# A graph network's states turned by VectorE squares and a way through HBM, five steps between its layers, columns node first

### What is the reference?

```python
# x (64, 128, 128) float32, adj (64, 128, 128) int32, weight (3, 128, 128)
A = (adj != 0).astype(x.dtype)
h = relu(layernorm(x))                      # over the last axis, eps 1e-5
for i in range(3):
    m = einsum('bnd,de->bne', h, weight[i])
    aggr = einsum('bst,bsd->btd', A, m)     # A transposed times m, for each graph
    gi, gh = aggr @ w_ih.T + b_ih, h @ w_hh.T + b_hh
    r = sigmoid(i_r + h_r);  z = sigmoid(i_z + h_z)
    n = tanh(i_n + r * h_n)
    h = (1 - z) * n + z * h
return x + h
```

### Which lines change?

The states of layers 1 and 2 of 13 groups each, those at least five steps behind the step that made them, reach nat by a square transpose on VectorE, a write to a scratch tensor in HBM and a read back in four quadrants, in place of four PE transposes and a ScalarE copy. Six upper-layer steps keep the PE transposes. The order of the steps gives five steps between the layers of a group. Columns of the state tiles now go node first and graph second, so the four graphs of a node lie beside each other and one graph's columns are four elements apart; the scratch tensors are read in runs of 128 elements. The results go the same way to out_nat, GpSimd adds the x that is already in SBUF, and the second load of x is gone.

```diff
-    order = [(0, 0), (0, 1), (0, 2), (1, 0), (1, 1), (0, 3), (2, 0), (1, 2), (2, 1)]
-    for i in range(4, GROUPS - 2):
-        order += [(l, i - l) for l in range(L)]
+    order = [(0, 0), (0, 1), (0, 2), (1, 0), (1, 1), (0, 3), (2, 0), (1, 2)]
+    for i in range(4, GROUPS):
+        order += [(0, i), (2, i - 3), (1, i - 1)]
     F = GROUPS - 1
-    order += [(0, F - 1), (1, F - 2), (0, F), (2, F - 3), (1, F - 1), (1, F), (2, F - 2), (2, F - 1), (2, F)]
+    order += [(1, F), (2, F - 2), (2, F - 1), (2, F)]
     STEPS = len(order)
...
+    FAR = 5
...
-        return order[n][0] == 0 and order[n][1] >= TURNED
+        l, g = order[n]
+        return n - at[(l - 1, g)] >= FAR if l else g >= TURNED
...
-    STATISTICS, NORMALISE, SQUARES, TAKE = 8, 6, 4, 2
-    THIRD = {STATISTICS: 1, NORMALISE: 2, SQUARES: 3, TAKE: 4}
-    STORE_SQUARES = 4
-    FIRST = 3 * L + 2
+    STATISTICS, AGGREGATE, NORMALISE, SQUARES, HIGH_PART, LOW_PART = 8, 7, 5, 3, 2, 1
+    CLOSER = {(TURNED, STATISTICS): 1, (TURNED, AGGREGATE): 1, (TURNED, NORMALISE): 2, (TURNED, SQUARES): 3,
+              (TURNED, HIGH_PART): 4,
+              (TURNED + 1, STATISTICS): 2, (TURNED + 1, AGGREGATE): 2}
+    STORE_SQUARES, RESIDUAL = 2, 5
...
+    rows_scratch = [scratch(f"rows_scratch{p}") for p in range(2)]
+    state_scratch = {l: scratch(f"state_scratch{l}") for l in (1, 2)}
+    out_scratch = [scratch(f"out_scratch{p}") for p in range(2)]
...
+        def far_steps(s, it):
+            n = s + SQUARES
+            return [Step(n, it)] if n < STEPS and order[n][0] and by_transfer(n) else []
...
+        def graph_columns(tile, b):
+            return tile[:, :].rearrange("p (c g) -> p c g", g=PER)[:, :, b]
+        def half_columns(tile, k):
+            return tile[:, :].rearrange("p (c g) -> p c g", g=PER)[:, :, k * PER // 2:(k + 1) * PER // 2]
+        def squares(tile):
+            return tile[:, :].rearrange("p (q c g) -> p q g c", g=PER, c=SQ)
...
-            def quadrant(tile, i):
-                return tile[i * SQ:(i + 1) * SQ, :].rearrange("a (g j b) -> a g j b", j=QUADS, b=SQ)
-            def load_squares(g, p):
-                for i in range(QUADS):
-                    sp.dma_start(quadrant(x_squares[p], i), x_blocks[i][:, bass.ts(g, PER), :, :]) \
-                        .then_inc(x_squares_loaded[p], 16)
+            def quadrant(tile, q):
+                return tile[q * SQ:(q + 1) * SQ, :].rearrange("a (r c) -> a r c", r=QUADS)
+            def quadrant_columns(dram, q):
+                return dram.rearrange("(r a) (q c) -> q a r c", a=SQ, q=QUADS)[q]
+            def write_rows(g, p):
+                sp.wait_ge(relu_squares_made, g - TURNED + 1)
+                sp.dma_start(rows_scratch[p][:, :], relu_squares[:, :]).then_inc(rows_written, 16)
+            def read_rows(g, p):
+                sp.wait_ge(rows_written, 16 * (g - TURNED + 1))
+                for q in range(QUADS):
+                    sp.dma_start(quadrant(h[0][p], q), quadrant_columns(rows_scratch[p], q)).then_inc(h0_loaded[p], 16)
+            def write_state(l, g):
+                sp.wait_ge(state_squares_made[l], g + l - TURNED + 1)
+                sp.dma_start(state_scratch[l][:, :], state_squares[l][:, :]).then_inc(state_written[l], 16)
+            def read_state(l, g):
+                sp.wait_ge(state_written[l], 16 * (g + l - TURNED + 1))
+                for q in range(QUADS):
+                    sp.dma_start(quadrant(nat[l], q), quadrant_columns(state_scratch[l], q)).then_inc(nat_loaded[l], 16)
+            def write_out(g, p):
+                sp.wait_ge(out_squares_made, g + 1)
+                sp.dma_start(out_scratch[p][:, :], out_squares[p][:, :]).then_inc(out_written, 16)
+            def read_out(g, p):
+                sp.wait_ge(out_written, 16 * (g + 1))
+                for q in range(QUADS):
+                    sp.dma_start(quadrant(out_nat[p], q), quadrant_columns(out_scratch[p], q)).then_inc(out_loaded, 16)
             def store(g, p):
-                sp.wait_ge(squares_ready, g + 1)
-                for i in range(QUADS):
-                    sp.dma_start(out_blocks[i][:, bass.ts(g, PER), :, :], quadrant(x_squares[p], i)).then_inc(stored[p], 16)
-            def transfer(g, p, count):
-                sp.wait_ge(relu_squares_made, g - 2)
-                sp.dma_start(bounce[p][:, :], relu_squares[p][:, :]).then_inc(bounce_written[p], 16)
-                sp.wait_ge(bounce_written[p], 16 * count)
-                for i in range(QUADS):
-                    sp.dma_start(quadrant(h[0][p], i), bounce_by_quadrant[p][i]).then_inc(h0_loaded[p], 16)
-            def store_rows(g, p):
+                sp.wait_ge(out_ready, g + 1)
+                store_rows(g, p, stored[p])
+            def store_rows(g, p, signal):
...
-                sp.wait_ge(stored[p], 16 * QUADS * count)
-                load_squares(g, p)
...
+            def period(i, p):
+                if not isinstance(i, int):
+                    rows = out = upper = stores = middle = loads = True
+                else:
+                    rows, out, upper = i + 1 <= F, 0 <= i - 4 < F - 2, 1 <= i - 2 <= F - 2
+                    stores, middle, loads = 0 <= i - 5 < F - 2, i <= F - 1, i + 5 <= F
+                if rows:
+                    write_rows(i + 1, 1 - p)
+                if out:
+                    write_out(i - 4, p)
+                if rows:
+                    read_rows(i + 1, 1 - p)
+                if out:
+                    read_out(i - 4, p)
+                if upper:
+                    write_state(2, i - 2)
+                if stores:
+                    store(i - 5, 1 - p)
+                if upper:
+                    read_state(2, i - 2)
+                if middle:
+                    write_state(1, i)
+                if loads:
+                    load_after(i + 3, 1 - p)
+                if middle:
+                    read_state(1, i)
...
-                pool.wait_ge(h_squares_made, st.g + 1)
-                pool.wait_ge(x_squares_loaded[st.parity], 16 * QUADS * (st.pair + 1))
-                pool.tensor_tensor(x_squares[st.parity][:, :], h_squares[st.parity][:, :], x_squares[st.parity][:, :],
-                                   ALU.add).then_inc(squares_ready, 1)
+                def by_quadrant(tile):
+                    return tile.rearrange("n (g q c) -> n g q c", g=PER, q=QUADS)
+                pool.wait_ge(out_loaded, 16 * QUADS * (st.g + 1))
+                if st.g0 >= 2 or st.in_loop:
+                    pool.wait_ge(stored[st.parity], 16 * st.pair)
+                pool.tensor_tensor(by_quadrant(out_rows[st.parity][:, :]),
+                                   out_nat[st.parity][:, :].rearrange("n (q g c) -> n g q c", g=PER, q=QUADS),
+                                   by_quadrant(x_all[:, bass.ts(st.g, COLS)]), ALU.add).then_inc(out_ready, 1)
...
-                    for last in st.user():
-                        act.wait_ge(aggregated[last.l], last.g + 1)
-                    act.copy(nat[st.ring][:, :], ps_t[:, :]).then_inc(nat_done[st.l], 1)
+                    if st.g0:
+                        act.wait_ge(aggregated[st.l], st.g)
+                    act.copy(nat[st.l][:, :], ps_t[:, :]).then_inc(nat_done[st.l], 1)
...
-                dve.transpose(relu_squares[st.parity][:, :], relu_nat[st.parity][:, :]).then_inc(relu_squares_made, 1)
+                if st.in_loop or st.g0 > TURNED:
+                    dve.wait_ge(rows_written, 16 * (st.g - TURNED))
+                dve.transpose(squares(relu_squares),
+                              relu_nat[st.parity][:, :].rearrange("n (g i b) -> n i g b", g=PER, b=SQ)) \
+                    .then_inc(relu_squares_made, 1)
+            def square_state(st):
+                dve.wait_ge(h_done[st.l - 1], st.g + 1)
+                dve.wait_ge(aggregated[st.l], st.g)
+                dve.transpose(squares(state_squares[st.l]), squares(state(st.l, st))).then_inc(state_squares_made[st.l], 1)
...
-                dve.transpose(h_squares[st.parity][:, :], h[L][st.parity][:, :]).then_inc(h_squares_made, 1)
+                if st.g0 >= 2 or st.in_loop:
+                    dve.wait_ge(out_ready, st.g - 1)
+                dve.transpose(out_squares[st.parity][:, :].rearrange("p (q g c) -> p q g c", g=PER, c=SQ),
+                              squares(h[L][st.parity])).then_inc(out_squares_made, 1)
...
+                for st in first_steps(s, it, SQUARES):
+                    square_rows(st)
+                for st in far_steps(s, it):
+                    square_state(st)
+                for st in leaving(s, it, STORE_SQUARES):
+                    square_out(st)
                 for st in first_steps(s, it, STATISTICS):
                     row_statistics(st)
+                for st in first_steps(s, it, AGGREGATE):
...
-                transpose4(ps_t, src).then_inc(transposed[st.l], 1)
+                for b in range(PER):
```

(161 more changed lines are left out.)

13 lines of the change are left out of this document (4 added, 9 removed).

### What did one profiled run look like?

The page is one execution under the profiler, slowest core; times in us unless marked ns, Lnnn a source line. Parts: engine busy times, 40 slices in busy tenths (PEclk is TensorE's granted clock), DMA queues, the critical chain, the costliest instruction groups (busy, mean ns, idle before and its releaser), DMA issues.

```text
span 288.0 us, 5138 instructions
## 1 busy us (share of the span) xinstructions
PE 272.5 (95%) x1437; PEld 228.2 (79%) x1437; DVE 210.2 (73%) x463; ACT 193.1 (67%) x345; POOL 154.4 (54%) x130
## 2 busy tenths in 40 slices
PE   7885997999999999999999999999999999999991
PEld 7663885888888888888888888888888888888880
DVE  3976766497778878698787778688667675665575
ACT  3664883776857786767858676767767757656632
POOL 2543528345295757656475846556655746543530
PEclk9999997999999999999999999999999999999998
DMA  8392041403216053553716263553416065220023
GB/s 216 85 220 75 36 110 38 110 0 69 79 44 144 36 92 92 101 118 71 148 47 124 84 101 84 102 117 76 74 45 103 36 100 84 36 36 2 2 37 110
DMA packets 104740, 23.65 MB, mean 82 GB/s; under 512 B 83984, under 2 KB 103056, under 8 KB 104720
## 3 DMA queue, kind: packets, MB, share of 16 engines
q1 hardware_dynamic: 103920, 23.02, 36.8%
q10 hardware_dynamic: 800, 0.39, 0.5%
HBM read 15.80 MB, written 7.60 MB: 81 GB/s over the span
## 4 chain that ended last, share of the span: by engine, by line
PE 82%; DVE 7%; ACT 4%; issue 3%; POOL 1%; DMA 1%; DVEq 0%; ACTq 0%; POOLq 0%
PE ps_g L901 13%; PE ps_r L908 7%; PE ps_r L909 7%; PE ps_r L910 7%; PE ps_z L909 7%; PE ps_z L908 7%; PE ps_z L910 7%; PE ps_t L850 5%; PE ps_hn L908 4%; PE ps_hn L909 4%; PE ps_hn L910 4%; PE ps_in L909 3%; PE ps_in L908 3%; PE ps_in L910 3%; DMA x_all<-in_x_dram 1%
## 5 line engine op out<-in xcount | busy, mean ns | idle before, releaser
L395 POOL TENSOR_TENSOR zd<-z,zd 128x512 f32<-128x512 f32 x47 | 60.3, 1283 | 51.7 <-DVE zd L715 51.4
L702 DVE SCALAR_TENSOR_TENSOR rh<-ps_hn,bh,r 128x512 f32<-128x512 f32 x48 | 36.0, 751 | 51.3 <-ACT r L527 47.0
L401 POOL TENSOR_TENSOR h_lo<-h,h_hi 128x512 fp32r<-128x512 f32 x30 | 38.8, 1294 | 46.7 <-ACT h_hi L565 46.7
L550 ACT ACTIVATE ps_n<-rh,bi 128x512 f32<-128x512 f32 x47 | 32.5, 692 | 16.0 <-DVE rh L708 16.0
L565 ACT CAST h_hi<-h 128x512 fp32r<-128x512 f32 x30 | 18.6, 622 | 34.8 <-DVE h L721 34.7
L527 ACT ACTIVATE r<-ps_r,b_rz 128x512 f32<-128x512 f32 x48 | 32.9, 685 | 12.8 <-PE ps_r L910 12.6
L715 DVE TENSOR_TENSOR zd<-h,ps_n 128x512 f32<-128x512 f32 x46 | 31.5, 685 | 10.2 <-ACT ps_n L550 7.7
L901 PEld LDWEIGHTS ps_g<-mask_all,nat 128*128 128x128 f32 x256 | 33.2, 191 | 3.6 <-ACT nat L503 1.1
L693 DVE TENSOR_TENSOR g_lo<-ps_g,g_hi 128x512 fp32r<-128x512 f32 x48 | 33.1, 689 | 1.9 <-ACT g_hi L521 1.9
L901 PE MATMUL ps_g<-mask_all,nat 128*128 128x128 f32 (+1 forms) x256 | 34.0, 276 | 0.0
L521 ACT CAST g_hi<-ps_g 128x512 fp32r<-128x512 f32 x48 | 28.1, 586 | 7.8 <-PE ps_g L901 7.8
(11 more groups left out here) (117 smaller groups left out, 632.2 us busy)
## 6 DMA issues: line engine op xcount, KB each, us to landing
x_all<-in_x_dram SPq DMA_DIRECT2D x16, 256.0 KB, 3.1
adj_raw<-in_adj_dram SPq DMA_DIRECT2D x16, 256.0 KB, 3.4
x_squares<-in_x_dram SPq DMA_DIRECT2D x52, 64.0 KB, 2.2
bounce<-relu_squares SPq DMA_DIRECT2D x13, 256.0 KB, 2.0
h<-bounce SPq DMA_DIRECT2D x52, 64.0 KB, 2.5
out_dram<-x_squares SPq DMA_DIRECT2D x52, 64.0 KB, 1.9
out_dram<-out_rows SPq DMA_DIRECT2D x2, 256.0 KB, 2.5
out_dram<-relu_nat SPq DMA_DIRECT2D x1, 256.0 KB, 2.6
```

Of the source, the lines that this page charges most:

```text
L395: pool.tensor_tensor(zd[st.ring][:, :], z_sb[st.ring][:, :], zd[st.ring][:, :], ALU.mult) \
L401: pool.tensor_tensor(h_lo[st.l + 1][st.parity][:, :], state(st.l + 1, st)[:, :], h_hi[st.l + 1][st.parity][:, :].bitcast(f32), ALU.subtract) \
L550: act.activation(ps_n[st.n % 2][:, :], rh[st.ring][:, :], ACT.Tanh, bias=bi[:, 2:3]).then_inc(n_done[st.l], 1)
L702: dve.scalar_tensor_tensor(out=rh[st.ring][:, :], in0=ps_hn[:, :], scalar=bh[:, 2:3], in1=r_sb[st.ring][:, :], op0=ALU.add, op1=ALU.mult). ...
```

### How fast was the old version?

| | |
|---|---|
| time, median of 3 runs | 291.98 us (291.26 to 292.13) |
| profiled execution, its own time | 289.83 us |
| its span | 288.0 us |
| PE busy | 272.5 us (95%) |
| VectorE (DVE) busy | 210.2 us (73%) |
| ScalarE (ACT) busy | 193.1 us (67%) |
| GpSimd (POOL) busy | 154.4 us (54%) |
| chain of work that ended last | PE 82%, DVE 7%, ACT 4%, issue 3%, POOL 1%, DMA 1% |
| DMA | 104740 packets, 23.65 MB; 83984 packets under 512 B |
| mean granted TensorE clock | 0.991 of full |

### Faster or slower?

The edit cost 10.3% of the run time.

The changed kernel took 321.41 us, median of 4 runs (320.54 to 323.44), against 291.62 us for the kernel before in the same runs: a ratio of 1.103, 95% interval 1.097 to 1.109. It is slower by 29.8 us; the profiled execution took 321.63 us, with a span of 319.8 us.

A forecast was written before the change was run, and what follows sets the result against it. PE's instructions were taken to set the pace from 60 to 260 us. 292.0 less 10 for removed PE transposes plus 1.5 for waits gave about 283.5 us, between 277 and 293, with a chance of 0.78 for faster.

The forecast's parts named there:

- PE is the pace, without a gap: From 60 to 260 us PE is busy without a gap, so the kernel goes at the pace of PE's instructions.
- 16.6 us for three steps: PE's time for three steps: 4.2 us of products and 0.89 us of ps_g each, 0.44 us of transposes in two.
- 26 groups of PE transposes leave, some 10 us on the path: 26 of 32 upper-layer transposes leave PE, 0.44 us each, 11.4 us in all, some 10 us on the path.
- The weight loads and ps_g writes keep their time: PE's ps_g matmuls: the sum adds nothing for columns four elements apart, leaving 0.89 us a step.
- the strongest way to the other side: Spread columns in weight loads and PSUM writes double 48 ps_g groups' matmuls: 43 us more, about 324 us; slower overall had 0.16.
- The spread writes into PSUM: PSUM writes of the 48 ps_g groups, four elements apart, named with the weight loads as possibly doubling each 0.11 us matmul.
- VectorE takes 704 ns for a square transpose: VectorE takes 26 more square transposes of 704 ns, 18 us; 14.1 us in three steps still fits PE's 15.3.
- 1 to 2 us for waits: Given back for PE waits that now show, as VectorE's uneven work hands PE g_lo and frees ps_hn and ps_in.
- The transfers arrive narrowly: Two DMA transfers of 2.0 to 2.5 us plus queueing fit narrowly inside two steps of 5 us before the ps_g matmul.
- Start and end within 1 us: The kernel's start and end should stay within 1 us of before.

### Why was the prediction wrong?

The forecast was 283.5 us, faster than before, in a range of 277 to 293; measured were 321.4 us. The main cause is the spread weight load: with the states' columns node first, the 32 aggregations of layers 1 and 2 (the ps_g groups) load their weights from float32 columns that stand 16 bytes apart. Such a load took 325 ns instead of 191, the group of eight matmul passes 1.74 us instead of 0.89, on the engine that sets the pace. Put alone into the kernel before, these loads made it 25.9 us slower (316.5 against 290.6 us).

Point by point:

- *PE is the pace, without a gap.* Right for the kernel before; it is also why what a pass gets longer, 0.106 us of the load's 0.134, comes onto the time in full. The forecast's 16.6 us for three steps is a slip: its own terms (3 x 4.2 + 3 x 0.89 + 2 x 0.44) give 16.2, and the trace has 16.2. The sum does not use it.
- *26 groups of PE transposes leave, some 10 us on the path.* The groups left; with adjacent loads, adjacent transposes and an early low part (a kernel that works on some wrong columns) it was 5.5 us faster than before. The sign was right, the size half.
- *The weight loads and ps_g writes keep their time.* This is the step that failed. The sum put it at nothing; it was only named as the strongest way to the other side, "twice as long" for all 48 ps_g groups, 43 us and 324 us in all. The factor was right (1.74 / 0.89), the number of steps was not: 32 groups load the transposed states (nat), 16 load layer 0's input (relu_nat) in adjacent columns, and 32 x 0.85 = 27 us. (On top of the forecast's 283.5 the 43 us would make 326, not 324.) That 324 us lay so near the measured 321.4 us is partly luck, since the second cost below filled the difference.
- *The spread writes into PSUM.* Named as an equal suspect. They cost nothing visible: with adjacent weights and spread writes the matmul took 275 ns, as before.
- *VectorE takes 704 ns for a square transpose.* Mis-sized: 1.04 to 1.13 us, since the transposes also read or write columns four apart. On the time it counted little: with the transposes alone put back to 701 ns the kernel took 318.4 us, 3.0 us less, and its runs had the better granted clock (0.982 to 0.997 after 0.975 to 0.984); beside adjacent loads the same edit took 7.6 us off (305.4 to 297.8).
- *1 to 2 us for waits.* Mis-sized: 11.1 us of PE's 200 us were waits. Their cause was one constant, which puts GpSimd's low part of the transferred layer-0 state one slot (the program's stretch for one step) ahead of its use instead of two. There it stands behind a multiply that waits for VectorE. Two slots ahead, the same kernel took 306.2 us, 15.2 us less, and PE had no gap in the 200 us.
- *The transfers arrive narrowly.* They arrived: no wait of PE ended with a transfer, in spite of 40.67 MB moved instead of 23.65. How narrowly was not read.
- *Start and end within 1 us.* Nearly: outside 60 to 260 us PE was idle for 14.1 us, and for 15.5 before. But the first 60 us ran at a granted clock of 0.91, after 0.97.

The account closes only roughly: 25.9 us for the loads and 15.2 for the late low part, less 11.4 counted for the transposes, make 29.7 us, and 29.8 were measured. Part of that is luck. The 15.2 us hold 1.4 us by which the kernel before itself took less in those runs, and some us that go with a better granted clock at the start; of the 11.4 only 5.5 were measured as a gain; and the costs overlap: adjacent loads alone took only 16.0 us off the changed kernel (305.4 us), because PE's waits ahead of ps_hn, the product that needs the low part, grew from 13.3 to 21.3 us.

On layout, the Trainium skill ("Advanced Engine Details and Errata", section "Memory Cachelines", SBUF) says that SBUF has lines of 16 bytes and that an access pattern which goes to another line with each access is penalised. The trace agrees: the weight loads at 16 bytes from column to column took 325 ns against 191, and the transposes 1131 ns against 704.

The same section says of PSUM that any non-contiguous pattern slows matmuls significantly. The runs show otherwise for these matmuls of 128 columns: 275 ns with adjacent columns and 275 ns with columns four apart, 0.89 us for a group of eight both ways. Whether products of 512 columns at 0.23 us would suffer, no run here shows.

### What carries over to other kernels?

When a change alters a layout, list every instruction that reads or writes the tile and price its stride on the engine that sets the pace; a suspicion whose price is larger than the whole expected gain belongs in the sum, not in a side sentence. An unchanged group in the same trace (here layer 0, same write, other load) tells which operand pays before any experiment. And in an in-order queue an instruction's place counts for more than its length: shortening VectorE's transposes by 21 us in all alone gave 3 us at most, moving one GpSimd instruction by a slot some 14. Before a difference of 3 us is read as a gain, look at the granted clock of both runs.

### What did the runs show of the hardware?

- A float32 weight load of 128 columns took 191 ns from adjacent columns and 325 ns from columns 16 bytes apart, and PE, which overlaps loads with matmuls, could hide little of it here: the load grew by 134 ns, the pass by 106 (from 0.11 to 0.22 us). The loads of the PE transposes of a state took 144 to 154 ns from adjacent columns and 205 to 211 from spread ones.
- Writing PSUM in float32 columns 16 bytes apart cost a 128-column float32 matmul nothing (275 ns both ways).
- VectorE's transpose of 128x512 float32 took 674 to 704 ns with adjacent columns, 1131 ns with both sides four apart, 1097 ns with the output alone in such columns, and 1036 ns where the input alone was.
- VectorE's mask instruction has no fixed price: the six of one form took 427 ns on average before, 757 to 787 ns in the kernels with the spread square transposes, and 1154 to 1171 ns in the three with short ones, with the same operands. What it met there was not tried.
- Executions of the same kernel differed in granted clock, and the time went with it: the changed kernel took 320.5 us at 0.984 and 323.4 us at 0.975.
